# Inverse norms by logarithm and exponential on ScalarE, key sums and scalings on GpSimd, in the local attention layers of a decoder

**Profiler page.** How to read it: one execution, slowest core, us unless ns; L and a number is a source line. 1 busy time by engine, 2 the same in 40 slices (tenths; PEclk the granted TensorE clock), 3 DMA queues, 4 the chain that set the end, 5 groups by cost and what they waited for, 6 DMA issues and landing times.

```text
span 291.4 us, 4438 instructions; the slowest of 8 cores (286.8 to 291.4 us)
## 1 busy us (share of the span) xinstructions
PE 254.9 (87%) x1425; PEld 172.0 (59%) x1425; DVE 193.0 (66%) x520; ACT 156.8 (54%) x414; POOL 101.9 (35%) x143
## 2 busy tenths in 40 slices
PE   5996899898897788989889988988898988998895
PEld 2483365796464445765467636863586556664683
DVE  1556992224822489747985599649975798569863
ACT  2341893334422158634983488527863588248841
POOL 3047000000201079205940297008900593039500
PEclk9799997999977999999999999999999999999999
DMA  7999999103700000000000900072004500000000
GB/s 166 190 325 347 281 291 290 45 0 105 261 0 0 0 2 2 1 2 0 0 2 7 358 0 2 0 241 127 0 0 153 213 0 3 0 0 3 0 2 10
DMA packets 3623, 24.98 MB, mean 86 GB/s; under 512 B 656, under 2 KB 1296, under 8 KB 2192
## 3 DMA queue, kind: packets, MB, share of 16 engines
q1 hardware_dynamic: 3456, 24.44, 26.8%
q10 hardware_dynamic: 144, 0.26, 0.3%
HBM read 24.63 MB, written 0.07 MB: 85 GB/s over the span
## 4 chain that ended last, share of the span: by engine, by line
PE 41%; DVE 29%; issue 16%; POOL 6%; ACT 4%; DMA 1%; POOLq 0%; DVEq 0%
DVE diff_own_keys L1748 5%; PE banks L158 5%; PE banks L1474 4%; DVE diff_own_keys L1765 4%; PE banks L1574 3%; PE banks L1508 3%; PE banks L919 3%; DVE diff_own_keys L1756 3%; DVE diff_own_keys L1754 3%; PE banks L929 2%; DVE k_norm L1774 2%; DVE ssq L1732 2%; PE banks L1397 2%; PE banks L1492 2%; PE banks L1438 2%
## 5 line engine op out<-in xcount | busy, mean ns | idle before, releaser
L194 POOL TENSOR_TENSOR ln_rstd<-ln_var_eps,minus_half 128x1 f32<-128x1 f32 x12 | 6.6, 548 | 125.2 <-DVE ln_var_eps L190 125.2
L1651 ACT ACTIVATE prob<-banks,exp_bias,rn 128x128 f32<-128x128 f32 x96 | 36.1, 458 | 3.4 <-DVE exp_bias L1790 3.0
L158 PE MATMUL banks<-band_bf,ident_bf 128*128 128x512 bf16 x132 | 37.7, 414 | 0.0
L1438 PE MATMUL banks<-own_kT,qT 128*128 128x256 f32 x96 | 26.8, 395 | 3.1 <-ACT qT L1632 2.7
L1367 POOL TENSOR_TENSOR rn<-ssq_floor,minus_half 128x4 f32<-128x4 f32 x24 | 29.0, 1209 | 0.5
L1358 POOL TENSOR_TENSOR rn<-ssq_floor,minus_half 128x4 f32<-128x4 f32 x24 | 24.9, 1038 | 2.0
L1474 PE MATMUL banks<-v,probT 128*128 128x65 f32 x192 | 24.5, 271 | 0.8 <-ACT probT L1659 0.8
L1474 PEld LDWEIGHTS banks<-v,probT 128*128 128x128 f32 x192 | 23.8, 192 | 2.3 <-issue 1.9
L1438 PEld LDWEIGHTS banks<-own_kT,qT 128*128 128x128 f32 x96 | 16.3, 189 | 13.7 <-ACT qT L1632 8.2
L1341 POOL TENSOR_SCALAR ssq_floor<-ssq 128x8 f32<-128x8 f32 (+1 forms) x30 | 8.1, 270 | 37.2 <-DVE ssq L1737 34.8
L158 PEld LDWEIGHTS banks<-band_bf,ident_bf 128*128 128x128 bf16 x132 | 14.1, 109 | 11.4 <-issue 4.1
(11 more groups left out here) (253 smaller groups left out, 549.0 us busy)
## 6 DMA issues: line engine op xcount, KB each, us to landing
w_local<-in_w_local SPq DMA_DIRECT2D x4, 2585.5 KB, 22.3
moe_weights_in_out<-in_w_local SPq DMA_DIRECT2D x2, 2585.5 KB, 11.6
moe_weights_in_out<-in_moe_w SPq DMA_DIRECT2D x4, 1024.0 KB, 17.2
layer_vectors<-in_layer_vectors SPq DMA_DIRECT2D x1, 1152.0 KB, 23.8
w_taylor<-in_w_taylor SPq DMA_DIRECT2D x2, 512.0 KB, 8.1
w_cross<-in_w_cross SPq DMA_DIRECT2D x1, 514.0 KB, 24.2
w_diff<-in_w_diff SPq DMA_DIRECT2D x1, 384.0 KB, 7.1
vectors<-in_vectors SPq DMA_DIRECT2D x1, 324.5 KB, 10.8
```

The costliest lines, as they stand in the source:

```text
L158: self.nc.tensor.matmul(self.bank[bank][:, :], self.identb[:, :], self.maskb[:, :], start=True, stop=True)
L1438: last = nc.tensor.matmul(self.scores[k][:, h * S:(h + 2) * S], self.qT[g % 2][:, c, :], self.kz[g % 2][:, c, :, :], start=False, stop=(h ...
L1651: last = nc.scalar.activation(core.prob[g][:, h * S:(h + 1) * S], self.scores[k][:, j * S:(j + 1) * S], ACT.Exp, bias=self.nb[k % 2][:, j: ...
```

**Starting point.**

- time, median of three runs: 294.56 us
- span of the profiled execution, slowest core: 291.4 us
- spans of the 8 cores: 286.8 to 291.4 us
- PE busy: 254.9 us (87%)
- VectorE (DVE) busy: 193.0 us (66%)
- ScalarE (ACT) busy: 156.8 us (54%)
- GpSimd (POOL) busy: 101.9 us (35%)
- chain that ended last: PE 41%, DVE 29%, issue 16%, POOL 6%, ACT 4%

**Task.**

```python
def l2norm(t):
    return t / jnp.maximum(jnp.linalg.norm(t, axis=-1, keepdims=True), 1e-12)

def attn_layer(x, Wqkv, qs, ksc, Wo):            # 16 heads of 64, inner width 1024
    q, k, v = jnp.split(x @ Wqkv, 3, -1)
    q, k, v = (sh(q), sh(k), sh(v))              # (b, heads, n, 64)
    q = l2norm(q) * qs
    k = l2norm(k) * ksc
    q = q * cos * scale + rotate_half(q) * sin * scale
    k = k * cos / scale + rotate_half(k) * sin / scale
    out = local_attention(q, k, v)               # windows of 32, softmax(8 * q k^T) v
    return out.transpose(0, 2, 1, 3).reshape(b, n, 1024) @ Wo

for i in range(6):
    x = attn_layer(shift_tokens(x), Wqkv[i], q_scale[i], k_scale[i], Wo[i]) + x
    x = ffn_layer(shift_tokens(x), ln_g[i], ln_b[i], W1[i], b1[i], W2[i], b2[i]) + x   # gated GELU
```

**Change tried.** The inverse norm moves from GpSimd (a power) to ScalarE: the logarithm of the floored sum, then the exponential of -0.5 times it, eight heads at once, two activations for each group. The floor moves from GpSimd to VectorE. The sum of the two rotation terms of the keys and the scaling of the keys move from VectorE to GpSimd, with semaphores of their own. The copy of the first part's turned probabilities moves from ScalarE to VectorE, that of the first part of the turned output from VectorE to ScalarE. Squares, sums of squares and logarithms get a buffer for each group instead of one for every second. The order of work on all four engines is new; the table load ahead of the exponentials (a dummy activation) becomes one of the logarithm, earlier in the layer. GpSimd goes on in the order shown for groups 2 and 3; `sum_queries` is the addition that GpSimd did before.

```diff
-    P_BY_DVE, P_BY_ACT = (1, 2), (0, 3, 4)
+    P_BY_DVE, P_BY_ACT = (0, 1, 2), (3, 4)
+    Y_BY_DVE, Y_BY_ACT = (3,), (0, 1, 2)
...
 GpSimd
-        def floor(heads, i, m):
-            pool.wait_ge(self.ssq_ready, m)
-            nc.gpsimd.tensor_scalar(self.ssc[i][:, heads], self.ssq[i][:, heads], NORM_FLOOR2, None, ALU.max).then_inc(
-                self.ssc_ready, 1)
-            pool.wait_ge(self.ssc_ready, m)
+        def sum_keys(n, g):
+            i = g % 2
+            pool.wait_ge(self.t_ready, n + 1)
+            if g >= 2:
+                pool.wait_ge(self.kn_ready, n - 1)
+            nc.gpsimd.tensor_tensor(self.sm[i][:, G:, :], self.t1[i][:, G:, :], self.t2[i][:, G:, :],
+                                    ALU.add).then_inc(self.smk_ready, 1)
+        def keys_by_norm(n, g):
+            i = g % 2
+            pool.wait_ge(self.smk_ready, n + 1)
+            pool.wait_ge(self.rn_ready, 2 * n + 2)
+            if g >= 2:
+                pool.wait_ge(self.k_turned, n - 1)
+            nc.gpsimd.tensor_tensor(self.kn[i][:, :, :], self.sm[i][:, G:, :], along(self.rn[g][:, G:], HD_F),
+                                    ALU.mult).then_inc(self.kn_ready, 1)
...
-                nc.gpsimd.tensor_tensor(self.rn[g][:, G:], self.ssc[i][:, G:], core.mhalf[:, 0:G],
-                                        ALU.pow).then_inc(self.rn_ready, 1)
...
-                nc.gpsimd.tensor_tensor(self.rn[g][:, 0:G], self.ssc[i][:, 0:G], core.mhalf[:, 0:G],
-                                        ALU.pow).then_inc(self.rn_ready, 1)
+            sum_keys(n0, 0)
+            sum_queries(n0, 0)
+            keys_by_norm(n0, 0)
+            sum_queries(n0 + 1, 1)
+            sum_keys(n0 + 1, 1)
+            keys_by_norm(n0 + 1, 1)
...
 ScalarE
+        def inverse_norm(g):
+            n = n0 + g
+            act.wait_ge(self.ssc_ready, n + 1)
+            nc.scalar.activation(self.ln_ssq[g][:, :], self.ssc[g][:, :], ACT.Ln).then_inc(self.rn_ready, 1)
+            act.wait_ge(self.rn_ready, 2 * n + 1)
+            nc.scalar.activation(self.rn[g][:, :], self.ln_ssq[g][:, :], ACT.Exp, scale=-0.5).then_inc(self.rn_ready, 1)
...
         square_first(1)
         square_first(0)
+        core.load_act_table(ACT.Ln)
         square(1)
         store_v(0)
+        inverse_norm(0)
+        square(2)
+        store_v(1)
         store_q(0)
         store_k(0)
-        if l > 0:
-            core.load_act_table(ACT.Exp)
-        square(2)
-        store_v(1)
+        inverse_norm(1)
+        square(3)
         store_q(1)
+        inverse_norm(2)
         store_k(1)
         exponent(0)
-        square(3)
-        store_p(0)
         store_q(2)
         store_k(2)
+        inverse_norm(3)
+        store_q(3)
         exponent(1)
         store_k(3)
-        store_q(3)
         exponent(2)
         exponent(3)
         exponent(4)
         store_p(3)
         store_p(4)
+        store_y(0)
         store_y(1)
         store_y(2)
         core.load_act_table(ACT.Gelu)
...
 VectorE
+        def floor(g):
+            dve.wait_ge(self.ssq_ready, self.halves_done(l, g))
+            nc.vector.tensor_scalar(self.ssc[g][:, :], self.ssq[g][:, :], NORM_FLOOR2, None, ALU.max).then_inc(
+                self.ssc_ready, 1)
...
         square_sums_first(0)
-        sum_keys(0)
-        keys_by_norm(0)
-        square_sums(1)
+        floor(0)
         cos_terms(1)
         sin_terms(1)
-        sum_keys(1)
-        keys_by_norm(1)
+        square_sums(1)
+        floor(1)
+        square_sums(2)
+        cos_terms(2)
+        floor(2)
+        sin_terms(2)
         maxima(0)
-        square_sums(2)
         exp_bias(0)
...
 TensorE
         project(self.piece_bank[2], 2, self.qk_proj)
+        if l > 0:
+            pe.wait_ge(self.x_summed, 2 * l)
+        project(self.vbank[1], NG + 1, self.v_proj)
         turn_q(0)
         turn_k(0)
-        if l > 0:
-            pe.wait_ge(self.x_summed, 2 * l)
-        project(self.vbank[1], NG + 1, self.v_proj)
-        scores(0)
+        project(self.piece_bank[3], 3, self.qk_proj)
         turn_q(1)
+        scores(0)
         turn_k(1)
-        project(self.piece_bank[3], 3, self.qk_proj)
+        turn_q(2)
         scores(1)
+        turn_k(2)
         turn_p(0)
-        turn_q(2)
-        turn_k(2)
-        values(0)
+        turn_q(3)
         scores(2)
         turn_k(3)
-        turn_q(3)
+        values(0)
         turn_p(1)
...
```

More of the change, by code:

```diff
@@ L1257, in __init__ @@
         self.xsT = core.sb("xsT", [P, S])
-        self.sq, self.t1, self.t2, self.sm = ([work[:, 2 * k + i] for i in range(2)] for k in range(4))
+        self.sq, self.t1 = [work[:, i] for i in range(NG)], [work[:, NG + i] for i in range(2)]
+        self.t2 = [work[:, NG + 2 + i] for i in range(2)]
+        self.sm = [core.sb(f"qk_rotated{i}", [P, 2 * G, HD_F]) for i in range(2)]
         self.kn = [core.sb(f"k_norm{i}", [P, G, HD_F]) for i in range(2)]
-        self.ssq, self.ssc = ([core.sb(f"{n}{i}", [P, 2 * G]) for i in range(2)] for n in ("ssq", "ssq_floor"))
+        self.ssq, self.ssc, self.ln_ssq = ([core.sb(f"{n}{i}", [P, 2 * G]) for i in range(NG)]
+                                           for n in ("ssq", "ssq_floor", "ssq_log"))
         self.rn = [core.sb(f"rn{i}", [P, 2 * G]) for i in range(NG)]
@@ L1271, in __init__ @@
         self.gl, self.hT = (h[:, 0:NF, :] for h in moe_h)
-        names = ("x0_kept", "rot_ready", "xs_ready", "xsT_ready", "qk_proj", "v_proj", "sq_ready", "sk_ready",
-                 "t_ready", "ssq_ready", "ssc_ready", "rn_ready", "sm_ready", "kn_ready", "q_turned", "k_turned",
+        names = ("x0_kept", "rot_ready", "xs_ready", "xsT_ready", "qk_proj", "v_proj", "sq_ready",
+                 "t_ready", "ssq_ready", "ssc_ready", "rn_ready", "smq_ready", "smk_ready", "kn_ready", "q_turned", "k_turned",
                  "q_stored", "k_stored", "v_stored", "scores_ready", "max_ready", "nb_ready", "exp_ready", "p_turned",
@@ L1278, in __init__ @@
         (self.x0_kept, self.rot_ready, self.xs_ready, self.xsT_ready, self.qk_proj, self.v_proj, self.sq_ready,
-         self.sk_ready, self.t_ready, self.ssq_ready, self.ssc_ready, self.rn_ready, self.sm_ready, self.kn_ready,
+         self.t_ready, self.ssq_ready, self.ssc_ready, self.rn_ready, self.smq_ready, self.smk_ready, self.kn_ready,
          self.q_turned, self.k_turned, self.q_stored, self.k_stored, self.v_stored, self.scores_ready, self.max_ready,
@@ L1337, in rotation, with sum_queries @@
                                     ALU.mult).then_inc(self.rot_ready, 1)
-        def floor(heads, i, m):
-            pool.wait_ge(self.ssq_ready, m)
-            nc.gpsimd.tensor_scalar(self.ssc[i][:, heads], self.ssq[i][:, heads], NORM_FLOOR2, None, ALU.max).then_inc(
-                self.ssc_ready, 1)
-            pool.wait_ge(self.ssc_ready, m)
+        def sum_queries(n, g):
+            i = g % 2
+            pool.wait_ge(self.t_ready, n + 1)
+            if g >= 2:
+                pool.wait_ge(self.q_turned, n - 1)
+            nc.gpsimd.tensor_tensor(self.sm[i][:, 0:G, :], self.t1[i][:, 0:G, :], self.t2[i][:, 0:G, :],
+                                    ALU.add).then_inc(self.smq_ready, 1)
+        def sum_keys(n, g):
+            i = g % 2
+            pool.wait_ge(self.t_ready, n + 1)
+            if g >= 2:
[3 more added lines that the diff above has]
+        def keys_by_norm(n, g):
+            i = g % 2
+            pool.wait_ge(self.smk_ready, n + 1)
+            pool.wait_ge(self.rn_ready, 2 * n + 2)
+            if g >= 2:
+                pool.wait_ge(self.k_turned, n - 1)
+            nc.gpsimd.tensor_tensor(self.kn[i][:, :, :], self.sm[i][:, G:, :], along(self.rn[g][:, G:], HD_F),
+                                    ALU.mult).then_inc(self.kn_ready, 1)
         pool.wait_ge(core.lvec_in, 16)
@@ L1349, in gpsimd @@
         for l in range(DEPTH):
[L1350 to L1356, removed]
-                nc.gpsimd.tensor_tensor(self.rn[g][:, G:], self.ssc[i][:, G:], core.mhalf[:, 0:G],
-                                        ALU.pow).then_inc(self.rn_ready, 1)
[L1360 to L1366, removed]
-                nc.gpsimd.tensor_tensor(self.rn[g][:, 0:G], self.ssc[i][:, 0:G], core.mhalf[:, 0:G],
-                                        ALU.pow).then_inc(self.rn_ready, 1)
+            n0 = NG * l
+            sum_keys(n0, 0)
[4 more added lines that the diff above has]
+            keys_by_norm(n0 + 1, 1)
+            sum_queries(n0 + 2, 2)
+            sum_keys(n0 + 2, 2)
+            keys_by_norm(n0 + 2, 2)
+            sum_queries(n0 + 3, 3)
+            sum_keys(n0 + 3, 3)
+            keys_by_norm(n0 + 3, 3)
             if l + 1 < DEPTH:
@@ L1406, in turn_q @@
                 pe.wait_ge(self.q_stored, n0 + g)
-            pe.wait_ge(self.sm_ready, n0 + g + 1)
+            pe.wait_ge(self.smq_ready, n0 + g + 1)
             sm = self.sm[g % 2][:, :, :].rearrange("p h e -> p (h e)")
@@ L1477, in values, with y_stored @@
```

(88 more changed lines are left out.)

**Predicted.** ScalarE was taken to bound the layer: 18.5 + 9.0 (loads) + 1.6 (activations) = 29.1 us, with waits 37.1 instead of 29.7; 7.4 us more, 44 in six layers, 339 us in all, 8 times in 10 between 310 and 357.

**After the run.** New time over old: 1.168, so slower.

The kernel after the change takes 351.35 us (median of five runs, 342.96 to 354.25), the one before 294.54 (median of five, 293.42 to 299.52). In some runs the cores of one half of the chip, or of both, read a lower clock and take a few per cent longer; without those runs the ratio is 1.168, with a 95% interval of 1.162 to 1.174, or about 344 us. The profiled execution spans 342.4 us where that of before spanned 291.4.

The account below looks back on a forecast made before the run.

Parts of the forecast that it names:

- the count of loads: On ScalarE, each local layer: logarithm, exponential and GELU make nine table loads, seven more than before, 7 x 1.283 = 9.0 us.
- the loads have no room on ScalarE: In each layer, ScalarE's 29.1 us of work plus waits of 3.9 + 2.0 + 1.0 us need at least 36 us.
- 7.4 us a layer: Forecast growth of each local layer, from 29.7 to 37.1 us; 44 us in six layers.
- The layer of the forecast: Local layer before the change, taken as 29.7 us with ScalarE busy for 18.5 us.
- three waits: ScalarE, each layer: can't work while waiting for the FFN and the outputs, 3.9 + 2.0 + 1.0 us.
- 1.1 us of others: Some waits between the engines, taking the layer from at least 36 us to 37.1 us.
- The rival: On ScalarE, one table serves logarithm and exponential, no load added: 287 us; chance of faster by over 2%: 0.15.
- 1.2 us a layer of relief on VectorE: First half of each layer: key scaling and key sums leave VectorE for GpSimd, gaining about 1.2 us a layer.

**Why the prediction was right.**

**The main cause.** ScalarE loads its function table anew between logarithm and exponential: nine loads of 1.283 us in a layer instead of two, 57 instead of 14 at these lines in all. With everything else of the change kept and one table loaded that serves both functions, a layer took 29.4 us instead of 39.7, and the fastest run 282.80 us instead of 342.96. With 43 added loads and their dummy activations alone put into the kernel before, it took 353.9 us.

**The sum of a layer, by the runs.** Before, 31.3 us. All of the change but the added loads: 29.4 (a gain of 1.9). With the loads, and dummy matmuls in TensorE's waits that kept its granted clock at 1.00: 38.0 (8.6 more, for 7 x 1.283 = 9.0 us of loads). Without the dummies, the clock falling as it did (0.87 to 0.91 over a layer): 39.7 (1.7 more). Six times the net 8.4 us is 50, and the span grew by 51.

**Right: the count of loads.** The prediction assumed that logarithm and exponential alternate like exponential and GELU in the trace of before, each with a table that lacks the other, and counted seven more loads a layer. The trace shows just these: four ahead of exponentials, three ahead of logarithms. That was the step with the most doubt in it: an assumption that the rows of before could not decide, and that came true.

**Right: the loads have no room on ScalarE.** The prediction added ScalarE's work in a layer to the time in which it must wait for the FFN and the outputs. This says more than its share of the whole span (54%): of the 11.8 us without work in a layer of before, only 4.1 lay in its first 16.7 us, where the norms are needed, and seven loads take 9.0. In the layer after, ScalarE was busy for 10.65 of the 10.9 us around the first three norms. Over that layer it has 30.0 us of work and 10.0 us in which it has none.

**Off in size.** 7.4 us a layer were forecast, 8.4 came. The layer of the forecast, 29.7 us, was a window from 166.5 to 196.2 us that is not one whole layer; from one start of a layer to the next it is 31.3 us, with 19.5 us of work on ScalarE and not 18.5. The fall of TensorE's clock was not in the sum, and it costs 1.7 us. Without it 6.7 us a layer would have come (38.0 less 31.3). ScalarE's time without work was put at 6.9 us by three waits and 1.1 us of others; it was 10.0. That the total came so near is partly luck: the layers before and after were both put too short (29.7 for 31.3, 37.1 for 39.7), and the two errors largely cancel.

**The rival had the right mechanism for another kernel.** It said that if one table serves both, the kernel ends at 287 us by 1.2 us a layer of relief on VectorE. With that table loaded explicitly, 1.9 us a layer were gained, and the fastest run took 282.80 us. GpSimd scales the keys in 614 ns where 780 had been assumed, and VectorE had 21.5 us of work in a layer instead of 24.3; that these make the gain is not shown, for the order of work and the copies changed as well. The Trainium skill, "ScalarE: Activation LUTs", section "Table sets: the hidden batching unit", says that a set with both functions exists and that logarithm then exponential takes one load. The run in which the set was named bears out both, with no load between logarithm and exponential. The changed kernel, in which nothing names that set, does not agree with the second: there every exponential of an inverse norm had a load ahead of it.

**What to carry to other kernels.**

Two functions that share a table in principle share it in a kernel only if the trace shows no load between them: before moving work to ScalarE, count the switches of function in program order and price each at the load's duration (1.283 us here, six times the 0.21 us of the activation that it served). Look where in the stage the engine has its free time, not at its share of the span. And when a change that relieves the bottleneck comes out 17% slower, look for one repeated row before discarding the rest: here naming one table turned a loss of some 50 us (342.96 against 293.42, fastest runs) into a gain of some 8 (282.80 against 291.29).

**What the runs showed that was not expected.**

A stall on ScalarE is paid twice in this kernel. While TensorE waited for keys it was busy for 1.03 us of 4.90, and in the stretch behind, its granted clock was 0.63; four score matmuls there (236.96 us) took 2.04 us, where the four of the group before them in the same layer (229.56 us), at a clock of 1.00, took 1.03.

```profile
229.56 1.03 PE L1455 MATMUL banks<-own_kT,qT 128*128 128x256 f32 x4
236.96 2.04 PE L1455 MATMUL banks<-own_kT,qT 128*128 128x256 f32 x4 [2.49 <-ACT own_kT L1660]
```

With dummy matmuls in the waits, the clock read 1.00 on a core over whole layers, and the layer was 1.7 us shorter (38.0 us instead of 39.7) though it held more work. The loads alone, put into the kernel before, brought such a fall too: a layer read 0.92 there instead of 1.00.
